# First feed-forward product in groups of 128 and 64 rows, and an earlier place for the next chunk's turn, in a ViT tower kernel

### What is the reference?

```python
b, l, d = hidden_states.shape          # 64, 36, 192
...
h = hidden_states + merged
n2 = _ln(h, g2, b2)                    # normalised over 192 features, gain and shift
ffn = jax.nn.gelu(n2 @ W1 + bf1, approximate=False) @ W2 + bf2     # 192 -> 768 -> 192
return h + ffn                         # a last layer norm follows
```

### What does the change do?

The first product's 192 features are split in 128 and 64 instead of 96 and 96. The second group, 64 features, stands twice: once on partitions 0 to 63 and once on 64 to 127; VectorE writes it twice before the turn (`n2s`), and W1's last 64 rows come twice from the host. The 384 tokens are split in two sets of 192 (`h`), each with a PSUM bank of its own. Three blocks of hidden features are taken together: first the 128-row products of all three, both sets, then the 64-row products, set 0 on rows 0 to 63 and set 1 on rows 64 to 127. The next chunk's turn is placed between the second and the third tile of the second product, and the two parts of the first product alternate with the tiles of the second product. The turn now waits for all three tiles of its chunk and for the copy, and writes banks 0 and 1. ScalarE's Gelu reads two banks at once. (`HC` is 192; `sp` starts three loads where there were two.)

```diff
         nt_ = ht
         kt = aqk[0:HALF, 2 * TOK:4 * TOK].rearrange("p (m t b) -> p m t b", m=2, t=T)
         ktf = aqk[0:HALF, 2 * TOK:4 * TOK].rearrange("p (m t) -> p m t", m=2)
-        FFC = 5 * D + 1 + FF
+        FFC = 5 * D + 1
         wf = aqk[0:HALF, 4 * TOK:4 * TOK + 2 * FFC].rearrange("p (m o) -> p m o", m=2)
-        w2s = aqk[:, 4 * TOK + 2 * FFC:6 * TOK + 2].rearrange("p (k o) -> p k o", o=D)
-        WQ, WK, WV, WO, WM, W1 = 0, D, 2 * D, 3 * D + 1, 4 * D + 1, 5 * D + 1
+        w1s = aqk[:, 4 * TOK + 2 * FFC:4 * TOK + 2 * FFC + 2 * FF].rearrange("p (s o) -> p s o", s=2)
+        w2s = aqk[:, 4 * TOK + 2 * FFC + 2 * FF:6 * TOK + 2].rearrange("p (k o) -> p k o", o=D)
+        WQ, WK, WV, WO, WM = 0, D, 2 * D, 3 * D + 1, 4 * D + 1
+        n2a = aht[:, 0:TOK]
+        n2b = aht[:, TOK:2 * TOK]
+        n2s = aqk[:, 2 * TOK:2 * TOK + 4 * TPR * P].rearrange("p (s n o) -> p s n o", s=2, n=TPR)
+        g2s = sb("g2s", [P, 4])
         less = aqk[:, 0:T * T].rearrange("p (t u) -> p t u", u=T)
         same = aqk[:, T * T:2 * T * T].rearrange("p (t u) -> p t u", u=T)
...
 
             sp.wait_ge(s_ps, PAIRS)
             sp.dma_start(wf, wffn).then_inc(s_wf, 16)
+            sp.dma_start(w1s, w1).then_inc(s_wf, 16)
+            sp.dma_start(g2s[:, :], g2b2).then_inc(s_wf, 16)
             sp.dma_start(w2s, w2).then_inc(s_wf, 16)
             sp.dma_start(lows, lower.partition_broadcast(P)).then_inc(s_low, 16)
...
 
             def n2_turn(i):
                 if i:
-                    pe.wait_ge(n2t_ready, 2 * i)
-                for n in range(TPR * i, TPR * i + TPR):
-                    pe.wait_ge(n2_ready, n + 1)
+                    pe.wait_ge(f1_ready, 6 * i - 2)
+                pe.wait_ge(n2_ready, (TPR + 1) * (i + 1))
+                for j in range(TPR):
                     for m in range(2):
-                        mm = pe.transpose(bank[0:HALF, 2 + m, n % TPR * P:n % TPR * P + P],
-                                          mrg[:, 2 + i % 2, n % TPR, m * HALF:(m + 1) * HALF], ident)
+                        mm = pe.transpose(bank[:, m, j * P:(j + 1) * P], n2s[:, i % 2, j, m * P:(m + 1) * P], ident)
                 mm.then_inc(n2_ps, 1)
 
-            def ffn1(i):
+            def ffn1(i, part):
                 pe.wait_ge(n2t_ready, 2 * (i + 1))
-                for k in range(FF // P):
-                    u = 6 * i + k
-                    if u >= 2:
-                        pe.wait_ge(f1_ready, u - 1)
-                    for kk in range(2):
-                        mm = pe.matmul(bank[:, 4 + u % 2, 0:CHUNK], wf[:, kk, W1 + k * P:W1 + (k + 1) * P],
-                                       nt_[:, kk, i * CHUNK:(i + 1) * CHUNK], start=(kk == 0), stop=(kk == 1))
+                units = range(3 * part, 3 * part + 3)
+                for k in units:
+                    if i or part:
+                        pe.wait_ge(f1_ready, 6 * i + k - 2)
+                    for h in range(2):
+                        pe.matmul(bank[:, 2 * (k % 3) + h, 0:HC], w1s[:, 0, k * P:(k + 1) * P],
+                                  n2a[:, i * CHUNK:(i + 1) * CHUNK].rearrange("p (j h b) -> p h j b", h=2, b=B)[:, h],
+                                  start=True, stop=False)
+                for k in units:
+                    for h in range(2):
+                        mm = pe.matmul(bank[:, 2 * (k % 3) + h, 0:HC], w1s[64 * h:64 * h + 64, 1, k * P:(k + 1) * P],
+                                       n2b[64 * h:64 * h + 64, i * CHUNK:(i + 1) * CHUNK].rearrange("p (j e b) -> p e j b", e=2, b=B)[:, h],
+                                       start=False, stop=True)
                     mm.then_inc(f1_ps, 1)
 
             def ffn2(n):
...
-            for i in range(1, GRID + 2):
-                if 1 <= i <= GRID:
-                    n2_turn(i - 1)
-                if i >= 2:
-                    for n in range(TPR * (i - 2), TPR * (i - 1)):
-                        ffn2(n)
-                if 1 <= i <= GRID:
-                    ffn1(i - 1)
+            n2_turn(0)
+            for i in range(GRID + 1):
+                if i < GRID:
+                    ffn1(i, 0)
+                if i:
+                    ffn2(TPR * (i - 1))
+                if i < GRID:
+                    ffn1(i, 1)
+                if i:
+                    ffn2(TPR * (i - 1) + 1)
+                if i + 1 < GRID:
+                    n2_turn(i + 1)
+                if i:
+                    ffn2(TPR * (i - 1) + 2)
 
         @block.vector
         def _(dve):
...
                 if i >= 2:
                     dve.wait_ge(n2_ps, i - 1)
                 for n in range(TPR * i, TPR * i + TPR):
-                    centre(1, mrg[:, 2 + i % 2, n % TPR, :], norm[:, n, :], n).then_inc(n2_ready, 1)
+                    centre(1, n2s[:, i % 2, n % TPR, 0:D], norm[:, n, :], n).then_inc(n2_ready, 1)
+                dve.wait_ge(n2_ready, (TPR + 1) * i + TPR)
+                dve.tensor_copy(n2s[:, i % 2, :, D:2 * P], n2s[:, i % 2, :, P:D]).then_inc(n2_ready, 1)
 
 
             def final(i):
...
             for n in range(NMIX2, NT):
                 mix_out(n)
             for i in range(GRID):
-                turned(i, n2_ps, n2t_ready, 2, "g2", "b2")
+                act.wait_ge(n2_ps, i + 1)
+                act.activation(n2a[:, i * CHUNK:(i + 1) * CHUNK], bank[:, 0, 0:CHUNK], ACT.Identity,
+                               scale=g2s[:, 0:1], bias=g2s[:, 1:2]).then_inc(n2t_ready, 1)
+                act.activation(n2b[:, i * CHUNK:(i + 1) * CHUNK], bank[:, 1, 0:CHUNK], ACT.Identity,
+                               scale=g2s[:, 2:3], bias=g2s[:, 3:4]).then_inc(n2t_ready, 1)
                 for k in range(FF // P):
-                    u = 6 * i + k
-                    act.wait_ge(f1_ps, u + 1)
-                    act.activation(hid[:, i % 3, k, :], bank[:, 4 + u % 2, 0:CHUNK], ACT.Gelu,
+                    act.wait_ge(f1_ps, 6 * i + k + 1)
+                    act.activation(hid[:, i % 3, k, :].rearrange("p (j h b) -> p h j b", h=2, b=B),
+                                   bank[:, 2 * (k % 3):2 * (k % 3) + 2, 0:HC].rearrange("p h (j b) -> p h j b", b=B), ACT.Gelu,
                                    bias=bf1s[:, k:k + 1]).then_inc(f1_ready, 1)
 
         @block.gpsimd
...
     def split(w):
 
         return w.reshape(2, HALF, -1).transpose(1, 0, 2)
+
+    def twice(v):
+
+        return np.concatenate([v, v[P:]])
 
     A, F = "L0_attn_", "L0_ffn_"
...
         "watt": np.stack([split(a[A + n]) for n in ("Wq", "Wk", "Wv", "Wpk", "Wpq")], axis=1),
         "wout": wout,
         "relt": np.stack([split(rel[::-1].T), split(rel.T)], axis=1),
-        "wffn": np.concatenate([split(a[F + n]) for n in ("Wq", "Wk", "Wv", "Wr", "Wo", "Wm", "W1")], axis=2),
+        "wffn": np.concatenate([split(a[F + n]) for n in ("Wq", "Wk", "Wv", "Wr", "Wo", "Wm")], axis=2),
+        "w1": np.stack([a[F + "W1"][0:P], np.concatenate([a[F + "W1"][P:], a[F + "W1"][P:]])], axis=1),
+        "g2b2": np.stack([v[s:s + P] for s in (0, P) for v in (twice(a[F + "g2"]), twice(a[F + "b2"]))], axis=1),
         "w2": a[F + "W2"].reshape(FF // P, P, D).transpose(1, 0, 2),
         "brow": np.stack([a[rows[n]] for n in BIAS_ROWS]),
         "col": np.concatenate([a[by_feature[n]].reshape(2, HALF).T for n in COLS], axis=1),
```

More of the change, by code:

```diff
@@ L50, with build @@
 WRAW = WCH + 6
-def build(nc, x, wtok, gb, watt, wout, relt, wffn, w2, brow, col, bf1, br, cst, lower, out):
+def build(nc, x, wtok, gb, watt, wout, relt, wffn, w1, g2b2, w2, brow, col, bf1, br, cst, lower, out):
     with ExitStack() as ctx:
@@ L360, in build @@
         block = ctx.enter_context(nc.Block())
+        HC = CHUNK // 2
         XCH = [(0, 1), (1, 3), (3, 5), (5, 7), (7, 9), (9, 11), (11, 12)]
@@ L743, in _ @@
                     if i == 3:
-                        pe.wait_ge(s_wf, 32)
+                        pe.wait_ge(s_wf, 64)
                     v2_row(i - 3)
```

### Where does the old version spend its time?

How to read it: one execution, slowest core, us unless ns; L and a number is a source line. 1 busy time by engine, 2 the same in 40 slices (tenths; PEclk the granted TensorE clock), 3 DMA queues, 4 the chain that set the end, 5 groups by cost and what they waited for, 6 DMA issues and landing times.

```text
span 527.8 us, 9656 instructions
## 1 busy us (share of the span) xinstructions
PE 467.0 (88%) x3938; PEld 377.1 (71%) x3938; DVE 347.0 (66%) x758; ACT 171.6 (33%) x308; POOL 179.3 (34%) x192
## 2 busy tenths in 40 slices
PE   2885999999999999999999797899897589999990
PEld 0565998999655777877777686658797447777760
DVE  2997966965343885699999477082597495667222
ACT  3122032011344400177777247441221043333320
POOL 0013032032660000398899226115400553333300
PEclk9996999999999999999999989799999569999996
DMA  8960020000030078334443724270000400100000
GB/s 338 431 247 0 2 69 1 1 0 2 22 114 0 1 203 245 66 76 81 72 77 63 205 68 134 73 129 21 2 1 2 130 1 5 42 24 23 24 22 22
DMA packets 56024, 40.11 MB, mean 76 GB/s; under 512 B 30332, under 2 KB 53772, under 8 KB 55244
## 3 DMA queue, kind: packets, MB, share of 16 engines
q1 hardware_dynamic: 52892, 34.71, 23.5%
q10 hardware_dynamic: 2832, 4.28, 2.3%
q0 software_dynamic: 256, 0.49, 0.3%
HBM read 26.41 MB, written 13.07 MB: 75 GB/s over the span
## 4 chain that ended last, share of the span: by engine, by line
PE 75%; DVE 13%; DMA 4%; issue 4%; ACT 2%; POOL 1%; POOLq 0%; SPq 0%; DVEq 0%
PE bank L505 15%; PE bank L888 8%; PE bank L660 6%; PE bank L583 6%; PE bank L898 6%; PE bank L491 5%; PE bank L623 5%; PE bank L761 3%; PE bank L683 3%; PE bank L671 3%; PE bank L732 2%; PE bank L712 2%; PE bank L843 2%; DMA arena_ht<-in_wtok 2%; DVE arena_nn L951 1%
## 5 line engine op out<-in xcount | busy, mean ns | idle before, releaser
L505 PE MATMUL bank<-arena_qk,arena_x 128*128 128x193 f32 x528 | 90.7, 332 | 5.0 <-DVE arena_x L946 5.0
L505 PEld LDWEIGHTS bank<-arena_qk,arena_x 128*128 128x128 f32 x528 | 88.5, 193 | 6.8 <-issue 6.7
L1530 POOL TENSOR_TENSOR arena_nn<-arena_nn,st 100x432 f32<-100x432 f32 x32 | 34.2, 1069 | 71.0 <-DVE st L1125 70.8
L888 PE MATMUL bank<-arena_ht,arena_qk 96*128 96x384 f32 x144 | 50.4, 509 | 1.3 <-ACT arena_ht L1439 1.3
L888 PEld LDWEIGHTS bank<-arena_ht,arena_qk 96*128 96x128 f32 x144 | 28.5, 200 | 20.7 <-issue 2.7
L1487 ACT ACTIVATE arena_x<-bank,bf1s 128x384 f32<-128x384 f32 x36 | 20.9, 581 | 55.8 <-PE bank L888 55.8
L898 PE MATMUL bank<-arena_qk,arena_x 128*128 128x192 f32 x216 | 37.1, 328 | 0.7 <-ACT arena_x L1487 0.7
L1426 ACT ACTIVATE arena_nn<-arena_nn 100x432 f32<-100x432 f32 x32 | 19.1, 597 | 56.4 <-POOL arena_nn L1530 56.4
L898 PEld LDWEIGHTS bank<-arena_qk,arena_x 128*128 128x128 f32 x216 | 35.0, 189 | 2.9 <-ACT arena_x L1487 2.6
L1505 POOL TENSOR_TENSOR arena_qk<-arena_nn 128x512 f32<-128x512 f32 x6 | 8.3, 1391 | 79.6 <-DVE arena_nn L951 79.6
L660 PE MATMUL bank<-arena_qk 32*36 32x72 f32 x768 | 34.0, 403 | 0.0
(11 more groups left out here) (188 smaller groups left out, 920.7 us busy)
## 6 DMA issues: line engine op xcount, KB each, us to landing
arena_x<-in_x SPq DMA_DIRECT2D x4, 1536.0 KB, 21.3
c_scratch<-arena_x SPq DMA_DIRECT2D x18, 216.0 KB, 3.7
arena_nn<-c_scratch SPq DMA_DIRECT2D x32, 121.5 KB
arena_ht<-in_wtok SPq DMA_DIRECT2D x4, 576.0 KB, 11.6
chosen_scratch<-arena_nn SPq DMA_DIRECT2D x2, 864.0 KB, 5.4
v_scratch<-arena_nn ACTq DMA_DIRECT2D x6, 288.0 KB, 3.8
arena_ring<-v_scratch SPq DMA_DIRECT2D x48, 36.0 KB
normed_scratch<-arena_nn SPq DMA_DIRECT2D x6, 288.0 KB, 2.8
```

Source lines behind the costliest of these rows:

```text
L505: mm = pe.matmul(bank[:, b, c0:c0 + D + 1], xs[:, slot(r), c, u, :], vw[:, a, u, c, :], start=(first and c == 0), stop=(last and c == CH - 1))
L888: mm = pe.matmul(bank[:, 4 + u % 2, 0:CHUNK], wf[:, kk, W1 + k * P:W1 + (k + 1) * P], nt_[:, kk, i * CHUNK:(i + 1) * CHUNK], start=(kk == ...
L1530: pool.tensor_tensor(sv, sv, mx[0:100, n % NR, :].unsqueeze(2).to_broadcast([100, H, T]), ALU.subtract).then_inc(s_sub, 1)
```

### How long did it take before?

| | us |
|---|---|
| median of 3 runs | 528.55 (527.46 to 528.98) |
| the profiled execution, its own time | 529.58 |
| its span in the trace | 527.8 |
| TensorE matmuls busy | 467.0 (88% of the span) |
| VectorE busy | 347.0 (66%) |
| ScalarE busy | 171.6 (33%) |
| GpSimd busy | 179.3 (34%) |
| mean granted TensorE clock | 0.95 of full speed |

### What happened to the run time?

The edit cost 0.9% of the run time.

| | before | after |
|---|---|---|
| median, us | 528.47 (527.31 to 528.98, 6 runs) | 532.97 (531.35 to 534.12, 6 runs) |
| ratio after / before | | 1.009, 95% interval 1.0067 to 1.0112 |
| the profiled execution, its own time | 529.58 | 532.22 |
| its span | 527.8 | 530.4 |
| TensorE matmuls busy | 467.0 | 463.6 |

The account below looks back on a forecast made before the run. TensorE was taken to bound the feed-forward stage. Turn waits +2.3, first turn +1.0, ScalarE's copies +1.5 and savings in chunks 0, 1 and 5 of -2.4 summed to about +2.3 us: 530.8 us, range 526.8 to 535.5.

Parts of the forecast that it names:

- The wait of the turn: Turns of chunks 3, 4 and 5 wait for VectorE's path; period at least 15.4 us, +2.3 us.
- The 64-row products: First product's 64-row pairs may overlap: 80 to 172 ns each, likeliest 2.9 us of 7.0 us a chunk.
- the lower bound of 80 ns: 64-row pairs overlap fully, 6.1 us a chunk; with VectorE's path a microsecond shorter too, about 525.5 us.
- the size of this saving: First product 0.7 us shorter per chunk; chunks 0, 1 and 5 give back 0.7 to 0.9 each, -2.4 us.
- The first turn: At the start of the feed-forward stage, the turn waits for all tiles and the copy: +1.0 us.
- ScalarE's copies after chunk 0: After chunk 0 no second product hides ScalarE's two copies, 1.23 us together: +1.5 us.
- The granted clock: A clock falling in the new waits, named as a slow-side possibility, with no size in the sum.
- The sum: All terms for the feed-forward stage together: about +2.3 us, forecast 530.8 us; slower had chance 0.51.

Follow-up runs that it names:

- the second profiled execution: The changed kernel, unaltered, traced in a later series on one chip with the filled-waits kernel; span 527.8 us.
- the second series: The changed kernel rerun unaltered on one chip with the kernel that has eight unread products before three turns; 531.26 us, ratio 1.0045.

### Why was the prediction right or wrong?

The kernel became slower (528.47 to 532.97 us) although TensorE had less to do. The main cause is VectorE's path ahead of the turn. After the last tile of a chunk is added, VectorE (with GpSimd's powers) needs 12.45 us until the normalised rows of a later chunk, with their second copy, are there. In the new order TensorE has 10.5 us of work in that time, so the turns of chunks 3, 4 and 5 wait 1.8 to 1.9 us each. The period is 15.3 us where it was 14.6, and where TensorE's work is now only 13.1 (6.26 + 6.2 + 0.65). With VectorE's last normalisation put behind that path, and TensorE's program unaltered, the period was 14.2 us and the kernel took 526.14 us, 0.58% less than before instead of 0.45 to 0.9% more (two series of the changed kernel). The path took away what the faster product gave; in the traced execution with the fall of the clock, that fall, in a wait that the path had made, is 1.6 of the 1.9 us that this stage became longer.

Point by point:

- The wait of the turn. The prediction said that the turn would come at about 11.1 us while VectorE's path takes 12 us and the copy 0.35, and gave a period of at least 15.4 us for three chunks. Measured: TensorE was ready after 10.5 us, the turn came after 12.45, the period was 15.3, and the chain of waits runs through that path. This step was right.
- The 64-row products. They were to come every 120 ns or so, 7.0 us for a chunk's first product (the lower bound of 80 ns had no row behind it; half of the 172 ns would be 86). Twelve records took 1.18 us, 98 ns each, and the 128-row ones 163 ns where 172 was assumed: 6.26 us for a chunk. The same 192 columns took 163 ns a record on all rows, so the two halves of the rows do overlap. The Trainium skill, "TensorEngine Tiling (Array Packing)", section "Theoretical Speedup", gives up to 2x for 64 rows or fewer; the trace shows 163 / 98 = 1.7x against the 128-row records, and 64-row products on one half alone were not run. The step that missed is the size of this saving: a chunk's first product became 1.5 us shorter (7.74 to 6.26) and not 0.7 to 0.9, and that of chunk 0, which runs in part at half clock, 2.0 us (10.7 to 8.7; 9.1 in the second profiled execution).
- The first turn. It was to start the stage 1.0 us later, a term for which the prediction gave no row. Measured from the first product of the unchanged earlier stage, at 407.47 and 406.70, the turn began 2.1 us later than before (17.20 against 15.11), as the copy of the 64 features took 0.66 us next to GpSimd's sums, and not 0.35, and no tile was turned any more while the next was normalised. The first product began 1.7 us later. In the second profiled execution of the changed kernel the two were 1.7 and 1.4 us.
- ScalarE's copies after chunk 0. They were to cost 1.5 us; TensorE stood idle 1.32 us for them, so this step was right and 0.2 us too high.
- The granted clock. The prediction named its fall in the new waits as a way to the slow side and put nothing for it into the sum. In one profiled execution the clock was 0.54 for 3.7 us after a 1.92 us wait, which cost 1.58 us; in another, after waits of 1.93 us, it stayed at 1.00. On one chip, with eight unread products in each wait, the median was 529.81 us against 531.26 (530.32 without one run of 538.74 us), and the intervals of the two ratios to before, 0.9991 to 1.0033 and 1.0015 to 1.0075, overlap; so what the clock costs on average is open. The Trainium skill, "TensorE: Matmul & The Clock Gate", section "Part 1: The HAM clock gate", says that "the default state is throttled, and activity releases the throttle"; the trace agrees in that the half clock came 0.85 us of work after an idle stretch, and went while TensorE worked.
- The sum. Between the same point of the earlier stage and the last sum of the kernel, before took 109.0 us, the changed kernel 109.4 in the execution without a fall of the clock and 110.9 in the one with it. So the sum of +2.3 us was too high by about 2 us for what it counted, chiefly through the undersized saving of the first product, and it left out the clock. The two errors pull against each other. That the kernel became slower was forecast by the right mechanism; that the first series, 4.5 us above before, came as near to the sum as it did is in part luck. What the sum counted came to +0.4 us in the trace, and the rest is the clock, for which it put nothing, and a part that stays open.

The rest of the 4.5 us between the first medians is open. The traces give 1.9 us for this stage, and 0.8 us of the pair's difference stood before it began, where only loads of weights differ and the second profiled execution was 0.3 us ahead of before. In the second series, side by side on one chip, the median of the changed kernel was 1.9 us above that of before (1.0 us without the run of 538.74 us), and the ratio 1.0045. Whether other executions of the first series had the clock fall after more than one turn was not traced.

The two halves of the change, alone, gave 528.45 us (grouping, old order; 0.9965 of before, interval 0.9931 to 1.0000) and 529.56 us (96-row product, new order; 0.9995, interval 0.9959 to 1.0031). With the old order and the new product the period was 14.95 us: the third tile of the second product waited 0.98 us for a PSUM bank that VectorE freed only behind the same path. The old kernel was thus already near VectorE's limit: 12.0 us of path against 14.6 us of TensorE, with one tile left to do behind it.

### What carries over to other kernels?

An engine at 100% busy can hide a second loop that is nearly as long. Before shortening its work, follow what each engine must do between one chunk's last result and the next thing that waits for it, and add the work that comes after; here 12.0 us of VectorE's path and 2.07 us of one tile stood right behind 14.6 us of TensorE. When work is moved earlier on one engine, check the order of the engine that feeds it: moving the normalisation that nobody waited for behind the one that TensorE waited for took the changed kernel, which stood at 1.0045 and 1.0090 of before in two series, to 0.9942, while the faster product alone, in the old order, gave 0.9965 (0.9931 to 1.0000). VectorE's new order in the kernel before was not run. Short new waits on TensorE can cost more than their length: one of 1.92 us was followed by 1.58 us more for the tile behind it.

### What did the runs show of the hardware?

- Products of 64 rows on the two halves of TensorE's rows, 192 columns in fp32, came every 98 ns (12 records in 1.18 us), although each brought its own load of 128 weight columns and each record lasts 323 ns. The 120 ns expected for loads of this size was too long.
- A wait of 1.92 us on a TensorE that was otherwise busy was followed by a granted clock of 0.54 in 3.7 us in one execution; waits of 1.83, 1.92 and 1.93 us in the same and in another execution were not. What decides it is open.
- VectorE's copy of 3 x 64 features took 0.30 us by itself and 0.66 us while GpSimd was adding (both in the profile after), and three sums of 128x192 took 0.91 us with GpSimd idle and 1.98 us while it was adding (the latter with VectorE's last normalisation put off). That GpSimd is the reason was not tested by itself.
